# Loading and splitting the first group's weights ahead of the adapter product, with eight idle matmuls behind x

### What is the reference?

```python
x = x + einsum('bij,bkj->bik', x, adapter[adapter_ids])        # x: 8 x 128 x 512, adapter: 16 x 512 x 512
q = rope(rmsnorm(x @ Wq.T, q_norm_w), pos)                     # 32 heads of 128
k = rope(rmsnorm(x @ Wk.T, k_norm_w), pos); v = x @ Wv.T       # 8 key/value heads
kc, vc = k_cache[block_table], v_cache[block_table]            # 512 cached keys, pages of 32
probs = softmax(q @ concat(kc, k).T * 128 ** -0.5, masked by cache_seqlens)
x = x + (probs @ concat(vc, v)) @ Wo.T
```

### What does the change do?

SyncE issues all weights of group 0 straight behind x, then waits for both adapter parts and issues groups 1 and 2. GpSimd issues none of them. The query weights of group 0 are split in four pieces of 128x512 instead of eight of 128x256. ScalarE and VectorE split group 0's K/V weights before the sine and the norms' preparation, and all of its query weights before they take the adapter's product out of PSUM. TensorE runs 8 idle matmuls behind x instead of 2.

```diff
@@ wq_pieces
-            columns = [slice(j * HPP * DIM, (j + 1) * HPP * DIM) for j in range(2)] if g == 0 else [slice(0, QW)]
-            return [(c, part) for part in columns for c in range(HC)]
+            return [(c, slice(0, QW)) for c in range(HC)]
@@ sync
-            sp.wait_ge(adapter_loaded[0], 16)
-            sp.dma_start(w_raw[:, 0, :, QW // 2:QW], qkv_w_t[0, :, :, QW // 2:QW]).then_inc(wq_loaded[0], 16)
-
-            sp.wait_ge(wq_first_loaded, 16)
+            load_w(0)
+
+            for part in range(ADAPTER_PARTS):
+                sp.wait_ge(adapter_loaded[part], 16)
             load_w(1)
-            sp.wait_ge(wkv_loaded[1], 16)
             load_w(2)
@@ gpsimd
-            pool.dma_start(w_raw[:, 0, :, QW:], qkv_w_t[0, :, :, QW:]).then_inc(wkv_first_loaded, 16)
-            pool.dma_start(w_raw[:, 0, :, 0:QW // 2], qkv_w_t[0, :, :, 0:QW // 2]).then_inc(wq_first_loaded, 16)
@@ scalar
+            for i in range(WKV_PIECES):
+                wkv_high(0, i)
             act.wait_ge(angles_done, 1)
             act.activation(sin_t[:, :], rest[:, :], ACT.Sin).then_inc(trig_done, 1)
             act.wait_ge(angles_done, 2)
             act.activation(cos_t[:, :], turns[:, :], ACT.Sin).then_inc(trig_done, 1)
 
             act.activation(exp_ahead[:, :], rest[:, 0:1], ACT.Exp)
+            for i in range(HC):
+                wq_high(0, i)
             for i in range(2):
-
-                wkv_high(0, i)
                 act.wait_ge(l0_done, i + 1)
                 half = yT_hi[:, i * HC // 2:(i + 1) * HC // 2, :].rearrange("p c s -> p (c s)")
                 act.activation(half, ps_l0[i][:, 0:Y_HALF], ACT.Copy).then_inc(yT_hi_done, 1)
-            for i in range(2 * HC - 2):
-                wq_high(0, i)
@@ scalar, step
-                if m == 0:
-                    for i in range(2 * HC - 2, 2 * HC):
-                        wq_high(0, i)
@@ vector
+            for i in range(WKV_PIECES):
+                wkv_low(0, i)
             dve.wait_ge(norms_loaded, 32)
...
+            wq_low(0, 0)
             rotation(0, rot_q)
             rotation(1, rot_k).then_inc(tables_done, 1)
+            wq_low(0, 1)
             make_mask()
+            wq_low(0, 2)
+            wq_low(0, 3)
             for i in range(2):
-                wkv_low(0, i)
                 dve.wait_ge(yT_hi_done, i + 1)
...
-            for i in range(2 * HC - 2):
-                wq_low(0, i)
@@ constants
-WQ_DVE_FIRST = (2 * HC, HC - 1, HC - 1)
+WQ_DVE_FIRST = (HC, HC - 1, HC - 1)
-WARM_BEFORE_X, WARM_AFTER_X, WARM_BEFORE_SCORES = 8, 2, (3, 5)
+WARM_BEFORE_X, WARM_AFTER_X, WARM_BEFORE_SCORES = 8, 8, (3, 5)
```

More of the change, by code:

```diff
@@ L241, in adapter_paged_attention @@
         wkv_loaded = [sem(f"wkv_loaded{i}") for i in range(2)]
-        wkv_first_loaded = sem("wkv_first_loaded")
-        wq_first_loaded = sem("wq_first_loaded")
         wq_loaded = [sem(f"wq_loaded{i}") for i in range(2)]
@@ L557, in wq_high @@
                 c, columns = wq_pieces(g)[i]
-                if g == 0 and i == 0:
-                    act.wait_ge(wq_first_loaded, 16)
-                elif i == len(wq_pieces(g)) - HC:
+                if i == 0:
                     act.wait_ge(wq_loaded[g % 2], 16 * (g // 2 + 1))
@@ L568, in wkv_high @@
                 if j == 0:
[L569 to L572, removed]
+                    act.wait_ge(wkv_loaded[g % 2], 16 * (g // 2 + 1))
+                    if g > 0:
                         act.wait_ge(kv_done, g)
@@ L782, in table, with wq_low, wkv_low @@
                 dve.wait_ge(table_op, done[0])
+            def wq_low(g, i):
+                c, columns = wq_pieces(g)[i]
+                dve.wait_ge(wq_hi_done, wq_before(g) + i + 1)
+                dve.tensor_tensor(w_lo[:, c, columns], w_raw[:, g % 2, c, columns], w_hi[:, c, columns].bitcast(F32),
+                                  ALU.subtract).then_inc(wq_lo_dve, 1)
+            def wkv_low(g, j):
+                dve.wait_ge(wkv_hi_done, WKV_PIECES * g + j + 1)
+                piece = slice(j * CPP, (j + 1) * CPP)
+                dve.tensor_tensor(w_lo[:, piece, QW:], w_raw[:, g % 2, piece, QW:], w_hi[:, piece, QW:].bitcast(F32),
+                                  ALU.subtract).then_inc(wkv_lo_done, 1)
             dve.memset(warm[:, :], 1.0).then_inc(warm_made, 1)
@@ L829, in make_mask @@
                                   ).then_inc(tables_done, 1)
[L831 to L841, removed]
             def wo_low(g, h):
@@ L1185, in wait_for_chunk @@
                 def wait_for_chunk(c):
-                    if m == 0:
-                        wait_for_query_weight(0, j * HC + c)
-                    elif j == 0:
+                    if j == 0:
                         wait_for_query_weight(m, c)
```

### What did one profiled run look like?

The page is one execution under the profiler, slowest core; times in us unless marked ns, Lnnn a source line. Parts: engine busy times, 40 slices in busy tenths (PEclk is TensorE's granted clock), DMA queues, the critical chain, the costliest instruction groups (busy, mean ns, idle before and its releaser), DMA issues.

```text
span 188.2 us, 3018 instructions; the slowest of 8 cores (175.4 to 188.2 us)
## 1 busy us (share of the span) xinstructions
PE 173.7 (92%) x985; PEld 154.6 (82%) x985; DVE 141.1 (75%) x316; ACT 124.2 (66%) x328; POOL 138.7 (74%) x151
## 2 busy tenths in 40 slices
PE   6529988899998999999999999999999999999993
PEld 2229867778796899889988999899989998988891
DVE  2542899969999799787788778877887776578541
ACT  2302789369684968698678876887688755676440
POOL 3870179759998999988599959995999697862050
PEclk9856999678888888888888888888888888888888
DMA  2599979999995073569990576051004100320001
GB/s 45 88 298 329 317 211 258 328 311 330 271 240 199 0 251 112 198 195 250 322 323 31 188 207 166 0 164 59 3 2 139 84 0 3 110 115 0 3 0 56
DMA packets 12943, 29.19 MB, mean 155 GB/s; under 512 B 1024, under 2 KB 5632, under 8 KB 11904
## 3 DMA queue, kind: packets, MB, share of 16 engines
q1 hardware_dynamic: 10704, 22.55, 39.5%
q0 software_dynamic: 1792, 6.29, 11.1%
q10 hardware_dynamic: 432, 0.16, 0.5%
HBM read 27.69 MB, written 1.31 MB: 154 GB/s over the span
## 4 chain that ended last, share of the span: by engine, by line
PE 71%; DVE 11%; DMA 11%; POOL 2%; issue 1%; ACT 1%; DVEq 0%
PE ps_early L1207 5%; PE ps_early L1234 5%; PE ps_late L1169 5%; PE ps_early L1227 5%; DMA w_raw<-qkv_w_t 5%; PE ps_early L1228 5%; PE ps_late L1170 5%; PE ps_late L1171 5%; PE ps_out L1274 4%; PE ps_out L1278 4%; PE ps_out L1275 4%; DMA probs<-adapter_w_t,adapter_at 4%; DVE w_lo L834 4%; PE ps_scores L1153 4%; PE ps_scores L1140 4%; PE ps_scores L1145 4%
## 5 line engine op out<-in xcount | busy, mean ns | idle before, releaser
L415 POOL TENSOR_SCALAR probs<-probs,row_inv 128x640 f32<-128x640 f32 x32 | 36.3, 1133 | 6.7 <-DVE row_inv L866 6.5
L858 DVE CUSTOM_DVE_ANT_0 probs<-ps_scores,mask,rstd 128x640 f32<-128x640 f32 x28 | 24.7, 881 | 12.7 <-PE ps_scores L1153 12.4
L588 ACT ACTIVATE probs<-probs,lowest 128x640 f32<-128x640 f32 x32 | 26.6, 831 | 9.7 <-DVE lowest L858 9.7
L409 POOL TENSOR_TENSOR wo_lo<-wo_raw,wo_hi 128x512 fp32r<-128x512 f32 x16 | 20.5, 1290 | 15.8 <-ACT wo_hi L583 15.8
L1169 PE MATMUL ps_late<-w_lo,yT_hi 128*128 128x256 f32 x88 | 27.5, 312 | 2.2 <-DVE w_lo L834 1.9
L1171 PE MATMUL ps_late<-w_hi,yT_lo 128*128 128x256 f32 x88 | 26.7, 304 | 0.0
L1170 PE MATMUL ps_late<-w_hi,yT_hi 128*128 128x256 f32 x88 | 26.7, 304 | 0.0
L583 ACT ACTIVATE wo_hi<-wo_raw 128x512 fp32r<-128x512 f32 x32 | 18.9, 627 | 4.6 <-PE ps_out L1278 4.6
L1169 PEld LDWEIGHTS ps_late<-w_lo,yT_hi 128*128 128x128 f32 x88 | 19.2, 218 | 3.4 <-DVE w_lo L834 2.3
L565 ACT ACTIVATE w_hi<-w_raw 128x512 fp32r<-128x512 f32 (+1 forms) x36 | 18.6, 581 | 1.0 <-DMA w_raw<-qkv_w_t 1.0
L1171 PEld LDWEIGHTS ps_late<-w_hi,yT_lo 128*128 128x128 f32 x88 | 19.3, 219 | 0.0
(11 more groups left out here) (175 smaller groups left out, 489.8 us busy)
## 6 DMA issues: line engine op xcount, KB each, us to landing
wo_raw<-out_w_t SPq DMA_DIRECT2D x8, 1024.0 KB, 9.0
w_raw<-qkv_w_t SPq DMA_DIRECT2D x7, 1024.0 KB, 11.7
w_raw<-qkv_w_t SPq DMA_DIRECT2D x8, 512.0 KB, 8.4
w_raw<-qkv_w_t POOLq DMA_DIRECT2D x2, 512.0 KB, 8.9
kt_turned<-kt_raw SPq DMA_DIRECT2D x1, 1024.0 KB, 4.5
probs<-x_t SPq DMA_DIRECT2D x1, 256.0 KB, 5.7
out<-out_sb SPq DMA_DIRECT2D x2, 128.0 KB, 1.8
kv_raw<-kv_cache,kv_at POOLq DMA_INDIRECT x8, 8.4
```

The costliest lines, as they stand in the source:

```text
L409: pool.tensor_tensor(wo_lo[:, h, :], wo_raw[:, g % 2, h, :], wo_hi[:, h, :].bitcast(F32), ALU.subtract).then_inc(wo_lo_pool, 1)
L415: pool.tensor_scalar(row, row, row_inv[:, n % 2, h:h + 1], 1.0, ALU.mult, ALU.mult).then_inc(normed, 1)
L588: act.activation(row, row, ACT.Exp, bias=lowest[:, n % 2, h:h + 1], scale=-1.0, accum_out=row_sum[:, n % 2, h:h + 1]).then_inc(exp_done, 1)
L858: dve.tensor_tensor_reduce(probs[:, s, h, :].rearrange("p (j k) -> p j k", j=2), score_banks(n, h)[:, :, 0:KHALF], mask[:, :].rearrange("p ...
```

### What were the times without the change?

| | before |
|---|---|
| time, median of 3 runs | 179.42 us (179.1 to 179.58) |
| span of the profiled execution, slowest core | 188.2 us |
| spans of the 8 cores in it | 175.4 to 188.2 us |
| TensorE busy | 92% |
| VectorE, ScalarE, GpSimd busy | 75%, 66%, 74% |
| bytes moved, mean rate | 29.19 MB, 155 GB/s |

### Faster or slower?

Slower: a run takes 2.1% more time than it did.

| | before | changed |
|---|---|---|
| time, median of 5 runs | 179.42 us | 183.25 us |
| ratio to before, 95% interval | | 1.0206 (1.0173 to 1.024) |
| adapter product starts on the 8 cores, median (range) | 11.7 us (11.3 to 12.9) | 17.0 us (15.7 to 17.9) |
| group 0's last query weights are taken up by ScalarE | 21.6 us (20.8 to 21.9) | 19.2 us (17.2 to 20.1) |
| group 0's query projection is done | 24.6 us (24.1 to 24.9) | 28.7 us (26.8 to 31.2) |

The change makes the kernel 3.8 us slower. The last three rows are read from the timelines of the eight cores (the end of the projection is taken at ScalarE's first square of the second query half). The head ends 4.1 us later, and the time grows by 3.8.

A forecast was written before the change was run, and what follows sets the result against it. Transfers and the order of work at the head bound the kernel up to 25 us, TensorE behind that. Landing 16, splits 5.2 and products 4.4 give 25.6 against 24.5; with clock loss about 1.5 us later: 180.9 us, 177.5 to 183.3.

The forecast's parts named there:

- The sum: At the head: 16 + 5.2 + 4.4 = 25.6 us for the projection's end against 24.5 before, about 1.5 us later in all.
- landing at 16: Group 0's weights land about 16 us, if they fill part of the slack hole and the cache gather ends last.
- 5.2 us of splits: ScalarE and VectorE, from weight landing to first projection: high part, four low parts, rotations, mask, y's low half, 5.2 us.
- 4.4 us of products: On TensorE, all 36 products of the projection take 4.4 us more behind the splits.
- the slack before 8 us: Transfer engines move only 73 GB/s until 8 us, so early weights could fill part of this hole.
- 19 us at the worst: Latest weight landing: some 3.4 MB after 8.75 us at 0.325 MB per us, if little flows earlier.
- no longer sets the start: The adapter product on TensorE no longer sets when the projection starts; no size given.
- the eight idle matmuls warm it: On TensorE behind x, eight idle matmuls warm the adapter product; no size given.
- A longer idle time of TensorE: TensorE stands idle longer ahead of the 36 products; a lowered clock may cost another microsecond.
- A shift of the head reaches the end whole: Behind the 25th microsecond TensorE is nearly always busy, so any shift of the head reaches the end whole.
- The other side: Weights land by 13 us, split hides behind adapter, warm product, projection ends near 22.5: 177.4 us; 0.32 for faster.

### Why was the prediction right in its direction and too small in its size?

The main cause of the 3.8 us is that the new transfers bring both inputs of the first projection late, and that the new order puts 4.9 us of work between the later one and the projection. All 1.5 MB of the first group's weights go out on SyncE's queue at about 2 us and share the transfer engines with the adapter's gather and the gather of the cached keys and values. So the query weights are taken up at 19.2 us in the median of the cores, 2.4 us sooner than before. But ScalarE and VectorE now split all of them before they touch the adapter's result y, and on each of the eight cores the projection starts 4.9 us behind that, at 24.1 in the median instead of 17.4, when before the change it ran on half the weights while the rest arrived. This is the path that set the projection: the chain of work that ended last passes on all eight cores through the transfer of the query weights.

The adapter is a second path, close behind. Its product starts at 17.0 us in the median instead of 11.7. In the kernel with the new transfers alone the projection started 1.0 us after ScalarE began on y; by that, an estimate, the adapter would have let the changed kernel's projection start 0 to 1.8 us sooner than it did (median 1.5).

So each path alone costs at least about as much as both together:

- with the new transfers alone, old order kept, the kernel took 182.35 us (ratio to before 1.0204, 1.014 to 1.0269);
- with the new order alone, old transfers kept, 184.66 us (1.0336); on six of the eight cores two table loads of ScalarE stand on its chain, and their price was not separated;
- with the whole change 183.25 us (1.0206);
- with the whole change but the weights issued behind the adapter's gather on its queue, 184.6 to 185.0 us, the table loads on the chain on all eight cores;
- with the weights behind the gather and the old order, 176.96 us (0.9933), the only one of these that is not slower than before.

Whether the gather is spared there by the shared queue or by the later issue of the weights was not separated.

Point by point:

- *Forecast: slower, 180.9 us, 0.57 for slower.* Measured slower, 183.25 us, at the upper edge of the range. The forecast was +1.5 us, the measured difference +3.8. The direction had the right mechanism behind it: the splits ahead of y set the projection.
- *The sum: landing at 16, 5.2 us of splits, 4.4 us of products, 25.6 against 24.5.* This is the step that failed, in its first term. The landing was at 19.2 us in the median of eight cores, 17.2 to 20.1, not 16. The splits took 4.9 us on every core and the products 4.6 in the median, near the forecast. With the measured landing the sum is 19.2 + 4.9 + 4.6 = 28.7, and 28.7 was the measured median end. (The single splits are not in the rows that the prediction points to. The trace of the kernel before has them on its core 3 as 0.63, 0.69 and 0.42 us, and the rotations with the mask as 1.34.)
- *Why 16 failed.* It supposed that the weights would fill part of the slack before 8 us and that the cache gather would end last. The cache gather did end last: its last part was issued at 10.4 to 11.0 us and its parts took 9.5 us or more, so it landed behind the query weights on every core. But the slack was hardly filled. On core 3 the transfers moved 110 GB/s from 4 to 8 us against 73 before, in 4 us some 0.15 MB more, and on the eight cores 68 to 123. From 8 to 16 us they moved 272 to 317 GB/s, a little less than the 325 of the sum. The bound of 19 us at the worst, reckoned from 3.4 MB at 0.325 MB per us, was the case that came.
- *The adapter product "no longer sets the start", and the eight idle matmuls warm it.* The first half held in the changed kernel, but by luck. The adapter's product started 5.3 us later, a cost that the prediction left out, and stayed off the path only because the weights were late too. Had they landed at 16, the adapter would have set the projection at 22.7 us (an estimate, from the 1.0 us above), 1.5 later than the 21.2 of the forecast. With the new transfers alone the adapter did set it, at a cost of 2.0%. The second half failed: the product took 5.2 to 6.2 us, on core 3 at a granted clock of 0.53, and TensorE had stood idle 2.9 to 5.9 us between the idle matmuls and the adapter.
- *A longer idle time of TensorE may cost another microsecond.* Not in the changed kernel as it stands: the late adapter product ends near the projection's start, and the products of core 3 ran at a granted clock of 1.00. Where the adapter came early and the splits late (the changed kernel with the weights behind the gather), the mechanism did show, and larger: on core 0 7.3 us for the products instead of 4.6, behind 6.8 us of idle time, at a granted clock of 0.58. The Trainium skill, "TensorE: Matmul & The Clock Gate", Part 1, says that the array is throttled by default and that activity releases it, and these rows agree.
- *A shift of the head reaches the end whole.* 4.1 us in the head gave 3.8 at the end. In the other direction it held less well: the kernel with the weights behind the gather and the old order ended its projection 2.8 us sooner than the kernel before, and was faster by 0.7% (0.4 to 0.9), about 1.2 us. Where the rest went stays open.
- *The other side: weights by 13 us, the split hidden behind the adapter, 177.4 us.* No core of the changed kernel had the query weights before 17.2 us, and the adapter product was not warm.

### What carries over to other kernels?

A transfer issued earlier on another queue is not free when the engines are already full: ask which transfer the next operation waits for, and issue what is needed later behind it, as the fastest kernel here does on one queue. In engines that run in order, work placed ahead of a result should be finished before that result arrives; here the weights for it came at 17 to 20 us, where the adapter product of the kernel before was done by 16 to 19. And where two paths meet, undo each alone and both together: here either alone brought the whole loss, and taking either away alone brought nothing back.

### What was not expected of the hardware?

- The idle matmuls helped only where the next work followed close. With eight of them and the adapter landing at the time of before (1.8 us behind them at most), its product took 3.7 to 4.2 us on all eight cores; with the adapter landing 2.9 us or more behind them it took 5.2 to 6.2.
- The new order costs ScalarE one more table load. Copies now stand between the first load (2.12 us) and the sine, and a second and a third load of 1.28 us each follow at 12.23 and 13.94 on core 3; in the kernel before there were two in all, at 2.13 and 8.30. In the changed kernel ScalarE waited for the weights in any case (1.72 us on that core). With the gather served first the split of the query weights began on core 0 at 18.72, right behind the exponential at 18.61 and with no wait for a transfer, so there the table loads stood in the path.
